# A recommender tower: one class of its sums as quarter-array products in four bursts

**Profile.** How to read it: one execution, slowest core, us unless ns; L and a number is a source line. 1 busy time by engine, 2 the same in 40 slices (tenths; PEclk the granted TensorE clock), 3 DMA queues, 4 the chain that set the end, 5 groups by cost and what they waited for, 6 DMA issues and landing times.

```text
span 252.6 us, 6252 instructions
## 1 busy us (share of the span) xinstructions
PE 235.3 (93%) x2491; PEld 218.2 (86%) x2491; DVE 151.5 (60%) x428; ACT 131.2 (52%) x267; POOL 160.5 (64%) x168
## 2 busy tenths in 40 slices
PE   0599989899896999999999999999999999999995
PEld 0266557898796999999999999999999999999994
DVE  7969799999999273942770493179048407901001
ACT  0277754568255507634963574496358448635121
POOL 5777778787777777777777777777777773000000
PEclk9999999999999999999999999999999999999999
DMA  5981003743611300311222031112213121210200
GB/s 116 343 226 34 13 13 76 212 129 71 182 36 48 74 17 16 75 48 23 51 41 58 13 76 40 35 32 55 54 16 72 27 43 18 52 38 7 59 3 1
DMA packets 14800, 16.07 MB, mean 64 GB/s; under 512 B 4908, under 2 KB 12640, under 8 KB 14777
## 3 DMA queue, kind: packets, MB, share of 16 engines
q1 hardware_dynamic: 9625, 13.10, 19.3%
q0 software_dynamic: 5152, 2.65, 6.8%
HBM read 10.05 MB, written 0.00 MB: 40 GB/s over the span
## 4 chain that ended last, share of the span: by engine, by line
PE 83%; DVE 5%; DMA 4%; ACT 4%; issue 2%; SPq 1%; DVEq 0%
PE banks L816 36%; PE banks L824 21%; PE banks L802 6%; PE banks L885 5%; PE banks L863 4%; PE banks L853 3%; PE banks L854 2%; ACT wr_mem L1078 2%; DMA sums<-sums 2%; DMA dense_sb<-in_dense_t 2%; DVE u_mem L651 2%; DVE wr_mem L519 2%; PE banks L785 1%; PE banks L845 1%; DVE one_hot L519 1%
## 5 line engine op out<-in xcount | busy, mean ns | idle before, releaser
L446 POOL DMA_INDIRECT rows<-in_tbl,idx x161 | 158.9, 987 | 49.9 <-issue 48.8
L816 PE MATMUL banks<-blocks,pairs 128*123 128x108 f32 (+1 forms) x1024 | 93.1, 250 | 3.2 <-issue 2.2
L816 PEld LDWEIGHTS banks<-blocks,pairs 128*123 128x123 f32 (+1 forms) x1024 | 91.5, 168 | 4.2 <-issue 2.9
L1024 ACT ACTIVATE sums<-banks 123x432 f32<-123x432 f32 (+2 forms) x104 | 55.5, 538 | 42.5 <-PE banks L816 40.1
L824 PE MATMUL banks<-sums,wr_mem 115*128 115x128 f32 (+3 forms) x496 | 58.7, 276 | 1.0 <-ACT wr_mem L1078 0.8
L824 PEld LDWEIGHTS banks<-sums,wr_mem 115*128 115x128 f32 (+3 forms) x496 | 56.7, 192 | 1.6 <-ACT wr_mem L1078 1.0
L1004 ACT ACTIVATE blocks<-feats 32x640 f32<-32x640 f32 (+1 forms) x64 | 36.3, 567 | 6.3 <-DVE banks L535 5.6
L647 DVE TENSOR_TENSOR h_sb<-banks,h_dense 128x512 f32<-128x512 f32 x7 | 4.8, 691 | 55.9 <-PE banks L854 55.9
L552 DVE TENSOR_TENSOR pairs<-banks,feats 128x512 f32<-128x512 f32 (+3 forms) x32 | 33.7, 1052 | 0.0
L546 DVE TENSOR_TENSOR pairs<-banks,feats 128x128 f32<-128x128 f32 (+8 forms) x116 | 30.5, 327 | 0.1
L533 DVE STREAM_TRANSPOSE feats<-rows 128x192 f32<-128x192 f32 (+3 forms) x27 | 14.6, 539 | 11.0 <-DMA rows<-in_tbl,idx 11.0
(11 more groups left out here) (73 smaller groups left out, 190.9 us busy)
## 6 DMA issues: line engine op xcount, KB each, us to landing
rows<-in_tbl,idx POOLq DMA_INDIRECT x161, 2.4
sums<-sums SPq DMA_DIRECT2D x8, 216.0 KB
hot_idx<-in_hot_ids SPq DMA_DIRECT2D x4, 320.0 KB, 7.0
hot_tables<-in_tbl SPq DMA_DIRECT2D x8, 125.0 KB
sums<-sums SPq DMA_DIRECT2D x8, 120.0 KB
wr_mem<-in_w_t SPq DMA_DIRECT2D x1, 896.0 KB, 8.7
wr_mem<-in_w_t SPq DMA_DIRECT2D x1, 768.0 KB, 6.8
sums<-sums SPq DMA_DIRECT2D x8, 90.0 KB
```

The lines of the kernel that those rows point to most:

```text
L446: pool.indirect_dma_start(rows[t % 2][:, f * K:(f + 1) * K], None, tables[f], bass.IndirectOffsetOnAxis(ap=idx[t % 2][:, f:f + 1], axis=0) ...
L816: last = pe.matmul(banks[0:ROWS[c], RING[k % 3], (r - r0) * width:(r - r0 + 1) * width], pairs[c][:, r, :], blocks[:, r, :, COL0[c]:COL0[c ...
L1024: act.activation(sums[0:ROWS[c], UNIT0[c]:UNIT0[c] + COLS[c], r0 * Q:(r0 + n) * Q].rearrange("w c (r q) -> w c r q", q=Q), banks[0:ROWS[c] ...
```

**Timings so far.**

| what | value |
|---|---|
| median of 3 runs | 255.07 us (254.5 to 256.25) |
| the profiled execution: its own time | 254.39 us |
| the profiled execution: span | 252.6 us, granted TensorE clock 1.0 |
| TensorE (PE) busy | 235.3 us, 93% |
| GpSimd (POOL) busy | 160.5 us, 64% |
| VectorE (DVE) busy | 151.5 us, 60% |
| ScalarE (ACT) busy | 131.2 us, 52% |
| chain of waits, by engine | PE 83%, DVE 5%, DMA 4%, ACT 4% |
| start of tile 6's and of tile 7's first product on the chain | 195.16 and 217.57 us |

**Computes.**

```python
e = stack([tbl_f[ids[:, f]] for f in range(26)], axis=1)          # 1024 x 26 x 32
x1 = einsum('bik,bjk,hij->bhk', e, e, W1) + b1                    # 128 maps
x2 = einsum('bik,bjk,hij->bhk', x1, e, W2) + b2                   # 128 maps
z = sum(concatenate([x1, x2], axis=1), axis=-1)                   # 1024 x 256
h = concatenate([z, dense_ctx], axis=1)
h = maximum(h @ W_top1 + b_top1, 0)                               # 272 -> 512
h = maximum(h @ W_top2 + b_top2, 0)                               # 512 -> 256
y = h @ W_top3                                                    # 256 -> 1
```

**Modification.** Class 1's products stay as they are, but the columns of `blocks` are ordered so that a bank holds the two halves of q one after the other. A product of class 0 becomes four: half of the partitions (two of the four groups q, 64 partitions) by 64 (or 59) of the rows of pairs, with 54 columns instead of 108; the two halves write to different banks. Class 0 is issued as four bursts of 8 rounds instead of eight fills of 4: one before z2_last and z1 of the tile before, one after them, one after hidden1 and one after z2_packed. hidden2 comes before z2_first. The sums use banks 2 to 5, hidden1 and hidden2 share bank 7, z goes to bank 6, and the hot products' banks follow. On VectorE M's products are made before the last fields are transposed. The order of the ids in the input changes to match.

```diff
-FILLS = [(1, r0, min(7, R - r0)) for r0 in range(0, R, 7)] + [(0, r0, 4) for r0 in range(0, R, 4)]
+HALVES, HALF_ROWS = 2, 64
+QH, PH = Q // HALVES, P // HALVES
+FILLS = [(1, r0, min(7, R - r0)) for r0 in range(0, R, 7)] + [(0, r0, 8) for r0 in range(0, R, 8)]
+FILL_BANKS = (2, 3, 4, 5, 2, 4, 2, 4, 2)
+FILL_AFTER = (0, 0, 0, 0, 1, 4, 5, 6, 7)
...
+        def fill_by_half(k):
+            c, _, n = FILLS[k]
+            return banks[0:ROWS[c], FILL_BANKS[k], 0:n * Q * COLS[c]].rearrange(
+                "w (h r q c) -> w r h q c", h=HALVES, q=QH, c=COLS[c])
...
-                for n in LATE:
-                    transpose(g, t, n, late=True)
+                transpose(g, t, 1, late=True)
+                transpose(g, t, 2, late=True)
                 pairs_free(g, t, 1)
                 feats_there(g, t, 1)
                 rows_of_m()
+                transpose(g, t, 3, late=True)
...
-                if k >= len(RING):
-                    pe.wait_ge(bank_drained, fill(g, t, k - 2))
-                width = COLS[c] * Q
+                if FILL_AFTER[k]:
+                    pe.wait_ge(bank_drained, fill(g, t, FILL_AFTER[k]))
+                if c == 0:
+                    pe.nop(nofuse=True)
+                cols = slice(COL0[c], COL0[c] + COLS[c])
                 for r in range(r0, r0 + n):
-                    last = pe.matmul(banks[0:ROWS[c], RING[k % 3], (r - r0) * width:(r - r0 + 1) * width],
-                                     pairs[c][:, r, :], blocks[:, r, :, COL0[c]:COL0[c] + COLS[c]],
-                                     start=True, stop=True)
+                    if c:
+                        last = pe.matmul(fill_by_half(k)[:, r - r0], pairs[c][:, r, :],
+                                         blocks[:, r, :, cols].rearrange("p (h q) c -> p h q c", h=HALVES),
+                                         start=True, stop=True)
+                        continue
+                    for w0 in range(0, ROWS[c], HALF_ROWS):
+                        ws = slice(w0, min(w0 + HALF_ROWS, ROWS[c]))
+                        for h in range(HALVES):
+                            half = slice(h * PH, (h + 1) * PH)
+                            last = pe.matmul(banks[ws, FILL_BANKS[k] + h,
+                                                   (r - r0) * (QH * COLS[c]):(r - r0 + 1) * (QH * COLS[c])],
+                                             pairs[c][half, r, ws], blocks[half, r, h * QH:(h + 1) * QH, cols],
+                                             start=True, stop=True)
                 last.then_inc(bank_filled, 1)
...
             def tile(g, t, first=False):
-                for k in range(P2_FILLS):
+                for k in range(P2_FILLS + 1):
                     sums_fill(g, t, k)
                 if not first:
                     z2_last(g, t - 1)
                     z1(g, t - 1, z_ps[:, 0, :]).then_inc(z_made, 1)
-                for k in range(P2_FILLS, len(FILLS)):
-                    sums_fill(g, t, k)
-                    if k == H1_AT:
-                        hidden1(g, t - 1)
+                sums_fill(g, t, P2_FILLS + 1)
+                hidden1(g, t - 1, first)
+                sums_fill(g, t, P2_FILLS + 2)
                 z2_packed(g, t)
-                z2_first(g, t)
-                hidden2(g, t - 1, first)
+                sums_fill(g, t, P2_FILLS + 3)
+                hidden2(g, t - 1)
+                z2_first(g, t)
```

More of the change, by code:

```diff
@@ L35 @@
 HOT_GROUPS = ((0, 1), (2,), (3, 4), (5, 6, 7))
-HOT_BANKS = (6, 7, 6, 7)
+HOT_BANKS = (7, 6, 5, 5)
 HOT_PARTS = 2
@@ L122 @@
 LOOPS = TILES // 2 - 1
-FILLS = [(1, r0, min(7, R - r0)) for r0 in range(0, R, 7)] + [(0, r0, 4) for r0 in range(0, R, 4)]
+HALVES, HALF_ROWS = 2, 64
+QH, PH = Q // HALVES, P // HALVES
+FILLS = [(1, r0, min(7, R - r0)) for r0 in range(0, R, 7)] + [(0, r0, 8) for r0 in range(0, R, 8)]
+FILL_BANKS = (2, 3, 4, 5, 2, 4, 2, 4, 2)
 P2_FILLS = sum(c for c, _, _ in FILLS)
-H1_AT, H1_KEPT_AT = P2_FILLS + 3, P2_FILLS + 5
+FILL_AFTER = (0, 0, 0, 0, 1, 4, 5, 6, 7)
 TURN_ORDER = (*range(U_P2M, REST_UNIT), *range(U_P2M))
@@ L131 @@
 PACKED_TURNS = (REST_UNIT - U_P2M) // 4
-assert max(n * COLS[c] * Q for c, _, n in FILLS) <= BANK and US <= BANK and max(ROWS) <= P
+assert max(n * COLS[c] * (Q if c else QH) for c, _, n in FILLS) <= BANK and US <= BANK and max(ROWS) <= P
 def weights_of(unit):
@@ L242, in dlrm_tower @@
             "p (f r) -> p f r", r=R)
-        RING = (2, 3, 4)
+        TURN_BANKS = (2, 3, 4)
         U_RING = (2, 3, 4, 5, 6, 7)
         U_ORDER = (*range(B0, FIELDS), *range(M0, B0), *range(M0))
-        z_ps = banks[:, 5, 0:2 * P].rearrange("h (l n) -> h l n", l=2)
-        h1_ps = banks[:, 6, :].rearrange("h (m n) -> h m n", n=P)
+        z_ps = banks[:, 6, 0:2 * P].rearrange("h (l n) -> h l n", l=2)
+        h1_ps = banks[:, 7, :].rearrange("h (m n) -> h m n", n=P)
         h2_ps = banks[:, 7, 0:TOP2 // P * P].rearrange("h (m n) -> h m n", n=P)
-        y_bank = banks[:, 5, 2 * P:(2 + Y_SETS) * P]
+        y_bank = banks[:, 6, 2 * P:(2 + Y_SETS) * P]
         def y_ps(tile):
@@ L270, in hot_bank @@
             return banks[:, HOT_BANKS[n], 0:len(fields) * hot_n(fields[0])].rearrange("p (i n) -> p i n", i=len(fields))
-        Z1_BANK, H1_BANKS, H2_BANKS = 0, (2, 3, 4, 6), (7, 1)
+        Z1_BANK, H1_BANKS, H2_BANKS = 0, (2, 3, 4, 5), (7, 1)
         vectors_loaded = sem("vectors_loaded")
@@ L847, in z1, with hidden1 @@
                 return last
-            def hidden1(g, t):
+            def hidden1(g, t, first=False):
                 pe.wait_ge(z_kept, g * 2 + (t + 1))
+                if not first:
+                    pe.wait_ge(h2_kept, g * 2 + t)
                 for m in range(TOP1 // P):
@@ L855, in hidden1, with hidden2 @@
                 last.then_inc(h1_made, 1)
-            def hidden2(g, t, first=False):
+            def hidden2(g, t):
                 pe.wait_ge(h1_kept, g * 2 + (t + 1))
-                if not first:
-                    pe.wait_ge(h2_kept, g * 2 + t)
                 for m in range(TOP2 // P):
@@ L890, in tile @@
             def tile(g, t, first=False):
-                for k in range(P2_FILLS):
+                if first:
+                    pe.wait_ge(hot_kept, len(HOT_GROUPS) - 1)
+                for k in range(P2_FILLS + 1):
                     sums_fill(g, t, k)
@@ L896, in tile @@
                     z1(g, t - 1, z_ps[:, 0, :]).then_inc(z_made, 1)
-                for k in range(P2_FILLS, len(FILLS)):
-                    sums_fill(g, t, k)
-                    if k == H1_AT:
-                        if first:
-                            pe.wait_ge(hot_kept, len(HOT_GROUPS) - 1)
-                        hidden1(g, t - 1)
-                        if first:
-                            hot(len(HOT_GROUPS) - 1)
-                z2_packed(g, t)
-                z2_first(g, t)
+                sums_fill(g, t, P2_FILLS + 1)
+                hidden1(g, t - 1, first)
+                sums_fill(g, t, P2_FILLS + 2)
+                z2_packed(g, t)
+                sums_fill(g, t, P2_FILLS + 3)
+                if first:
+                    z2_first(g, t)
+                    hot(len(HOT_GROUPS) - 1)
+                hidden2(g, t - 1)
                 if first:
                     pe.wait_ge(hot_kept, len(HOT_GROUPS))
-                hidden2(g, t - 1, first)
+                else:
+                    z2_first(g, t)
             for n in range(EARLY_DENSE, len(DENSE_PARTS)):
@@ L935, in _ @@
                     weights = s1[:, col:col + n] if j is None else u_mem[:, j, col:col + n]
-                    last = pe.transpose(banks[0:n, RING[k % 3], i * H:(i + 1) * H], weights, ident[:, :])
+                    last = pe.transpose(banks[0:n, TURN_BANKS[k % 3], i * H:(i + 1) * H], weights, ident[:, :])
                 last.then_inc(turn_made, 1)
             pe.wait_ge(turn_kept, TURNS)
+            hot(2)
+            pe.wait_ge(hot_kept, 2)
             z2_first(0, 0, start=True)
-            hot(2)
             pe.wait_ge(weights_moved, 16 * (PACK_DMAS + 1))
@@ L1023, in drain @@
                 act.wait_ge(bank_filled, fill(g, t, k + 1))
+                if c:
+                    made = banks[0:ROWS[c], FILL_BANKS[k], 0:n * Q * COLS[c]].rearrange("w (h n) -> w h n", h=HALVES)
+                else:
+                    made = banks[0:ROWS[c], FILL_BANKS[k]:FILL_BANKS[k] + HALVES, 0:n * QH * COLS[c]]
                 act.activation(
[L1025 to L1028, removed]
+                    sums[0:ROWS[c], UNIT0[c]:UNIT0[c] + COLS[c], :].rearrange("w c (h n) -> w h c n", h=HALVES)[
+                        :, :, :, r0 * QH:(r0 + n) * QH],
+                    made.rearrange("w h (n c) -> w h c n", c=COLS[c]), ACT.Copy).then_inc(bank_drained, 1)
             def keep_z(g, t):
@@ L1049, in drains @@
                 act.wait_ge(cross_m_moved, (g * 2 + t) * 16)
-                for k in range(len(FILLS)):
+                for k in range(P2_FILLS):
                     drain(g, t, k)
```

(12 more changed lines are left out.)

**After the run.** Change in run time: +2.8%.

The changed kernel takes 262.39 us (median of 4 runs, 260.75 to 263.12) against 254.78 us for the kernel before (4 runs): a ratio of 1.028, 95% interval 1.0214 to 1.0346. It is slower by 2.8%, where 252.0 us and a gain of 1.2% had been forecast. The profiled execution has a span of 261.3 us, 8.7 more than before's 252.6.

The account below looks back on a forecast made before the run. TensorE and GpSimd's gathers were both taken to pace the kernel at about 22.4 us a tile, so only the last tile's start and length could gain: -2.5 - 1.4 + 0.9 = -3.0, giving 252.0 us, range 249.8 to 255.5.

Parts of the forecast that it names:

- the price of the quarter-array products: Class 0 on TensorE: about 17 ns a record, 256 records in 4.4 us a tile instead of 6.87.
- The way named for the other side: Class 0: small products bound by issue, 37 ns a record, 9.4 us a tile, about 272 us; slower overall given 0.14.
- the gathers set when tile 7 can start: Start of the last tile: near 215.0 us instead of 217.57, behind the last gather's transposes and late copies; 2.5 us gained.
- the last tile itself: Tile 7's start to class 0's end, 16.39 us before: 6.87 out, 4.4 and 1.1 of packed units in; 1.4 us less.
- the 0.4 that was allowed ahead of the first burst: Last tile: the first class 0 burst waits on its banks' drain, a loss of about 0.4 us.
- The larger last drain: End of the last tile, before the moves of the sums: a larger drain, a loss of 0.5 us.

**Why the prediction was wrong, and where it was right.**

**The main cause, which the prediction did not have: the last group of hot products was moved to the end of tile 1.** The prediction took its sum from the last two tiles and held that everything ahead of them only had to keep up with the gathers. It did not price tile 1, where the change also reorders work, and its one way to lose time was a slow issue of small products. In tile 1 these 6.7 us of products moved from behind hidden1 to behind z2_first. What waits for them (copies of the hot features, transposes, ScalarE's copies into `blocks`) takes 8.35 us up to the first product of tile 2. Before, 9.7 us of class 0, z2 and hidden2 were still to run on TensorE in that time; after, only hidden2 was. TensorE idled 6.40 us, then ran class 1 of tile 2 with a granted clock of 0.50 in its first 4.0 us (6.40 us in all, instead of the 4.54 of tile 3), and tile 2 began at 113.40 instead of 105.31 us. Moving these products alone in the kernel before made it 262.06 us; moving them back in the changed kernel (with z2_packed ahead of the third burst and hidden2 ahead of z2_first in that tile) made it 251.97. All class 0 products stayed as they were each time, full in the first and quarters in the second. The move alone costs 7.45 us of the 7.61 that the whole change lost.

**Right: the price of the quarter-array products.** 17 ns a record and 4.4 us a tile were expected from the hot products' pace; the trace shows 64 records in 1.14 us, 18 ns each, and 4.4 us for the four bursts of tile 7 on the chain (4.6 us of busy time a tile in the mean). The way named for the other side, 37 ns a record whatever their size and 272 us in all, did not come. Whether the columns or the smaller weights set the pace, these runs do not separate. Four quarter records, the work of one full record, took 72 ns; one after the other, each at half of the full record's 112 ns for half its columns, they would take 224 ns by estimate. The Trainium skill says in "TensorEngine Tiling (Array Packing)", under Tiling Modes, that tiles of the array operate independently and can load weights and multiply in parallel. The 72 ns agree with that.

**Right, but only with the hot products back: the gathers set when tile 7 can start.** The forecast was that the last gather lets tile 7 start at 215.0 us instead of 217.57; with the hot products put back tile 7 starts at 215.22, behind a gather whose rows are read at 212.76. In the changed kernel as it was the start is 226.34, and VectorE does not wait for that gather: a kernel that is 8 us late has a bound elsewhere.

**Mis-sized: the last tile itself.** From the start of tile 7 to the end of its class 0 the forecast gave 16.39 - 1.4 + 0.4, about 15.4 us; it is 15.98, both in the changed kernel and with the hot products put back. Class 0 has its 4.4, and the 0.4 that was allowed ahead of the first burst came (class 1 with the gap behind it went from 4.32 to 4.73 us). But the forecast had no term for the stretch behind each of the other borders: z2_last went from 2.73 to 2.88 us, the first pair of hidden1's products from 0.24 to 0.42, z2_packed's records from 1.1 to 1.31, so 0.15 to 0.2 us each. The same page of the Trainium skill says there that a change of the tiling mode drains the engine. The longer stretches agree in kind; no run separates a drain from another cause. The larger last drain was right in kind: 0.5 us were allowed, and from there to the end it took 19.0 us instead of 18.64, with ScalarE's last drain at 0.90 instead of 0.54.

With the hot products back the terms close: 217.57 - 215.22 = 2.35 us from the start, 0.41 from the last tile, 0.36 lost behind it, together 2.40, and the spans differ by 252.6 - 250.2 = 2.4. The forecast of 252.0 us therefore described the change without this one move, and missed the change. That it meets 251.97 us so closely is luck in part: its sum took 3.0 us from 255.07, while the medians side by side differ by 2.64 (254.61 against 251.97). And part of the 2.35 is chance of one execution: the kernel before began tile 1 at 79.12 us, 1.40 later than with the hot products back, and its TensorE ran without a break from there.

**Why the later tiles gave nothing back.** A tile of the changed kernel can be shorter than before's 22.41 us: tile 6 takes 21.50. But from tile 2 to tile 7 it needs 112.94 us, before 112.10. Three stretches eat the gain: the slow clock in tile 2 (1.86 us more for class 1), 1.69 us of issue ahead of tile 5 at the way back of TensorE's loop, and class 1 of tile 5 at a granted clock of 0.72 in the mean (6.11 instead of 4.54 us).

**What to carry to other kernels.**

When a change makes one engine's work shorter and reorders it, look for the places where another engine waits for one piece of it, above all in the first and the special iterations, and count what is left on the first engine to run in the meantime: here a piece whose result needs 8 us on two other engines had to stand at least 8 us ahead of the end of its tile. A sum taken from the steady state is not the time of the kernel; put the starts of all iterations of both kernels side by side first. And a move that opens a gap on TensorE can be paid twice, once in the gap (6.40 us here) and once in the slower clock behind it (1.86 us).

**What the runs showed of the hardware.**

Float32 products of 64 partitions by 64 (or 59) weights and 54 columns, on four quarters of the array in turn, took 18 ns a record (64 in 1.14 us), so 72 ns for the four that do the work of one full record of 123 weights and 108 columns, which took 112 ns. The full-array products behind such a burst took 0.15 to 0.2 us longer than the same products before (2.88 instead of 2.73 us for z2_last).

A gap of 1.94 to 6.40 us on TensorE was followed in several places by a granted clock of 0.50 (1.2 GHz) for about 3 to 4 us of work, but not in all: the kernel before idled 2.24 us ahead of tile 1 and went on at 1.00 (2.4 GHz), while the changed one idled 2.40 us there and took 6.10 us for class 1. With the hot products put back, a gap of 1.88 us ahead of tile 7 cost nothing (4.54 us for class 1).
